# Graph attention over an 8192 by 8192 adjacency matrix: smaller pieces in row block 6, the check of the marks on the transposed tile, and a reordered tail

**Profiler page.** The page is one execution under the profiler, slowest core; times in us unless marked ns, Lnnn a source line. Parts: engine busy times, 40 slices in busy tenths (PEclk is TensorE's granted clock), DMA queues, the critical chain, the costliest instruction groups (busy, mean ns, idle before and its releaser), DMA issues.

```text
span 685.1 us, 23351 instructions
## 1 busy us (share of the span) xinstructions
PE 621.2 (91%) x10470; PEld 614.6 (90%) x10470; DVE 589.9 (86%) x963; ACT 569.3 (83%) x597; POOL 274.5 (40%) x326
## 2 busy tenths in 40 slices
PE   4798769999999999999989999899889999999990
PEld 4698769999999999999989999799889999999990
DVE  3689999789988999999968898688877899798987
ACT  2697758899969996999949999599967999699950
POOL 4199972252334209932316113432126233431032
PEclk9999989999999999999999999999999999999995
DMA  8999999999999999999999999999999999999910
GB/s 167 107 109 109 108 108 97 107 109 108 109 119 109 108 110 118 108 109 110 109 119 108 108 109 117 110 110 109 108 119 108 110 109 107 119 107 107 90 25 18
DMA packets 44775, 72.87 MB, mean 106 GB/s; under 512 B 1664, under 2 KB 17024, under 8 KB 44672
## 3 DMA queue, kind: packets, MB, share of 16 engines
q0 software_dynamic: 40128, 67.11, 98.5%
q1 hardware_dynamic: 2336, 2.36, 1.1%
q10 hardware_dynamic: 2208, 1.87, 1.0%
HBM read 270.57 MB, written 2.10 MB: 398 GB/s over the span
## 4 chain that ended last, share of the span: by engine, by line
PE 62%; DMA 14%; DVE 10%; POOL 6%; issue 5%; ACT 2%; another core or an unknown queue 1%; ACTq 0%; DVEq 0%; POOLq 0%
PE acc L914 48%; DMA marks<-in_adj_dram 13%; PE turned L898 12%; DVE edges L658 3%; DVE edges L652 2%; DVE seen L684 2%; POOL tree L430 1%; POOL tree L432 1%; ACT signs L518 1%; PE acc L851 1%; DMA w_in<-in_L_gnn_W_dram 1%; POOL marks L378 1%; ACT raw L484 1%; POOL tree L410 0%
## 5 line engine op out<-in xcount | busy, mean ns | idle before, releaser
L518 ACT ACTIVATE signs<-f1row,f2huge 128x1024 fp8e4<-128x1024 f32 x512 | 539.3, 1146 | 21.1 <-DVE edges L652 19.3
L914 PE MATMUL acc<-parts,edges 128*128 128x130 f16 x8192 | 512.0, 221 | 6.2 <-DVE edges L652 3.2
L914 PEld LDWEIGHTS acc<-parts,edges 128*128 128x128 fp8e5 x8192 | 479.6, 98 | 7.7 <-DVE f1row L593 4.3
L652 DVE TENSOR_TENSOR edges<-turned,signs 128x512 int32<-128x512 int32 x256 | 175.7, 686 | 59.6 <-PE turned L898 51.8
L684 DVE TENSOR_TENSOR seen<-seen,marks 128x512 int32<-128x512 int32 x256 | 219.1, 856 | 0.3
L898 PE MATMUL turned<-ident,marks 128*128 128x128 bf16 x2048 | 157.4, 220 | 29.6 <-DVE edges L658 15.4
L658 DVE TENSOR_TENSOR edges<-turned,edges 128x512 int32<-128x512 int32 x256 | 174.6, 682 | 0.3
L378 POOL DMA_DIRECT2D marks<-in_adj_dram x76 | 58.4, 771 | 259.3 <-DVE seen L684 223.2
L898 PEld LDWEIGHTS turned<-ident,marks 128*128 128x128 bf16 x2048 | 125.6, 98 | 34.1 <-DVE edges L658 23.0
L484 ACT COPY raw<-acc 128x390 f32<-128x390 f32 (+1 forms) x48 | 18.3, 459 | 60.1 <-PE acc L914 59.2
L259 POOL TENSOR_TENSOR sums<-h,q 128x520 f32<-128x520 f32 (+1 forms) x15 | 17.8, 1189 | 16.2 <-DVE parts L264 16.2
(11 more groups left out here) (111 smaller groups left out, 212.8 us busy)
## 6 DMA issues: line engine op xcount, KB each, us to landing
marks<-in_adj_dram POOLq DMA_DIRECT2D x54, 1024.0 KB, 50.7
marks<-in_adj_dram POOLq DMA_DIRECT2D x18, 512.0 KB, 55.4
x_all<-in_x_dram SPq DMA_DIRECT2D x1, 2048.0 KB, 8.9
out_dram<-dev ACTq DMA_DIRECT2D x7, 256.0 KB, 10.6
marks<-in_adj_dram POOLq DMA_DIRECT2D x4, 256.0 KB, 58.4
out_dram<-dev SPq DMA_DIRECT2D x1, 256.0 KB, 2.6
w_in<-in_L_gnn_W_dram ACTq DMA_DIRECT2D x2, 16.0 KB, 5.4
a_in<-in_L_gnn_a_dram ACTq DMA_DIRECT2D x1, 0.5 KB, 6.8
```

The costliest lines, as they stand in the source:

```text
L518: nc.scalar.activation(signs8[:, d % 4, :, c], f1row[:, side], ACT.Relu, bias=f2huge[:, 2 * d + c:2 * d + c + 1], scale=HUGE, saturate=Fal ...
L652: nc.vector.tensor_tensor(pos32[:, d % 4], turned32[:, d % 2], signs32[:, d % 4], ALU.bitwise_and) \
L914: last = nc.tensor.matmul(at(kind, k), made[:, d % 4, P * k:P * k + P, c], parts[:, t, kind], start=(d == 0 and c == 0 and k == k0), stop= ...
```

**Timings so far.**

| what | value |
|---|---|
| time, median of 3 runs | 685.99 us (685.45 to 688.16) |
| the profiled execution: its time, its span | 686.93 us, 685.1 us |
| busy: TensorE, VectorE, ScalarE, GpSimd | 621.2, 589.9, 569.3, 274.5 us |
| the queue of the adj loads | 67.11 MB, 98.5% of the span |
| mean busy share of the DMA engines, 620 to 640, 640 to 650, 650 to 660, 660 to 670 us | 1.13, 0.97, 0.28, 0.01 |
| the chain that ended last, by engine | PE 62%, DMA 14%, DVE 10%, POOL 6%, issue 5%, ACT 2% |

**Computes.**

```python
h = x @ W                                   # x 8192 x 64, W 64 x 64
f1, f2 = h @ a[:64, 0], h @ a[64:, 0]
e = leaky_relu(f1[:, None] + f2[None, :], 0.01)
e = where(adj > 0, e, -1e12)                # adj 8192 x 8192 int32, 0 or 1
att = softmax(e, axis=1)
x = layernorm(x + elu(att @ h), axis=-1)    # 8192 x 64, f32
```

**Modification.** Row block 6 is loaded in single chunks, as row block 7 was. A look ORs the transposed tile in PSUM into `seen`, every pair at once, so a load no longer waits for looks. x is loaded in two halves, by two queues. For the last two pairs the products of the positive kind come first, then those of the negative kind; GpSimd adds and weighs the positive sums while VectorE does the negative ones, whole and not bank by bank. All bounds but that of the marks are judged by GpSimd in row block 4; that of the marks is summed over partitions by a product with a column of ones, and one VectorE operation sets the flag.

```diff
@@ pieces, landing @@
+            if s == S - 2:
+                return [(D * c, D) for c in range(CH)]
...
+            if s == S - 2:
+                return alone_loaded[2 + d0 // D][half], 16
@@ x: sync queue half 0, scalar queue half 1 @@
-            sp.dma_start(x_all[:].rearrange("p g e f -> p g (e f)"), x.rearrange("(g p e) f -> p g (e f)", p=P, e=HALF)) \
-                .then_inc(x_loaded, 16)
+            load_x(sp, 0)
...
+            load_x(act, 1)
@@ gpsimd, load @@
                     pool.wait_ge(turned_done, (s - 1) * ND + d0 + doubles)
-                    pool.wait_ge(seen_made, ((s - 1) * ND + (d0 + doubles + D - 1) // D * D) + 1)
@@ gpsimd @@
+            def verdict():
+
+                pool.wait_ge(bound_ready, 2)
+                nc.gpsimd.partition_all_reduce(bounds[:, 0:4], bound[:, 0:4], P, RMAX).then_inc(bounds_ready, 1)
+                pool.wait_ge(bounds_ready, 1)
+                link(nc.gpsimd.tensor_tensor(beyond[:, 0:1], bounds[:, 0:1], bounds[:, 1:2], ALU.add))
...
+                nc.gpsimd.tensor_scalar(beyond[:, 0:1], beyond[:, 0:1], -1.0, 1.0, ALU.mult, ALU.add).then_inc(verdict_ready, 1)
...
+                    if s == 4 and c == 7:
+                        verdict()
...
-            pool.wait_ge(bound_ready, 3)
-            nc.gpsimd.partition_all_reduce(bounds[:], bound[:], P, RMAX).then_inc(bounds_ready, 1)
...
+            pool.wait_ge(bank_out, AB)
+            pool.wait_ge(ab_ready, 1)
+            link(nc.gpsimd.tensor_tensor(sums[:, 0], raw[:, 0, :, 0:F1], raw[:, 0, :, F1:GC], ALU.add))
+            nc.gpsimd.tensor_tensor(sums[:, 0], sums[:, 0], ab[:, 0, (S - 1) * T:S * T].to_broadcast([P, T, F1]), ALU.mult) \
+                .then_inc(last_high, 1)
@@ vector, look @@
-                nc.vector.tensor_tensor(both, both, marks32[:, c // 2, tiles, left:left + w], ALU.bitwise_or) \
-                    .then_inc(seen_made, 1)
+                nc.vector.tensor_tensor(seen[:], turned32[:, d % 2], seen[:], ALU.bitwise_or).then_inc(seen_made, 1)
@@ vector, one @@
+                        if last and d >= ND - 2:
+                            continue
                         with_sign(s, d)
+                        look(s, d)
+                        without_sign(s, d, s * ND + d)
@@ vector, the end @@
+            for d in (ND - 2, ND - 1):
+                with_sign(S - 1, d)
+                look(S - 1, d)
+            dve.wait_ge(edges_made, S * ND * 2 - 2)
+            for d in (ND - 2, ND - 1):
+                without_sign(S - 1, d, S * ND - 2)
             look_over()
...
-            for kind in range(2):
-                for b, (k0, k1) in enumerate(SPANS):
-                    dve.wait_ge(bank_out, AB * kind + b + 1)
...
+            dve.wait_ge(bank_out, 2 * AB)
+            link(nc.vector.tensor_tensor(sums[:, 1], raw[:, 1, :, 0:F1], raw[:, 1, :, F1:GC], ALU.add))
+            link(nc.vector.tensor_tensor(sums[:, 1], sums[:, 1], ab[:, 1, (S - 1) * T:S * T].to_broadcast([P, T, F1]), ALU.mult))
+            dve.wait_ge(last_high, 1)
...
+            dve.wait_ge(odd_summed, 1)
+            dve.wait_ge(verdict_ready, 1)
+            nc.vector.tensor_scalar(flag[0:1, :], f1wide[0:1, 0, 0:1], beyond[0:1, 0:1], 0.5, ALU.add, ALU.is_gt) \
+                .then_inc(flag_ready, 1)
@@ tensor, super_block @@
-                for d in range(ND):
+                for d in range(ND - 2 if last_one else ND):
...
+                if last_one:
+                    for step, (kind, made) in enumerate(((0, pos8), (0, pos8), (1, neg8), (1, neg8))):
+                        pe.wait_ge(edges_made, (s * ND + ND - 2) * 2 + step + 1)
+                        weighted(s, kind, made, ND - 2 + step % 2, None)
+                    pe.wait_ge(bound_ready, 3)
+                    nc.tensor.matmul(f1wide[0:1, 0, 0:1], bound[:, 4:5], h[:, 0, F:F1], start=True, stop=True).then_inc(odd_summed, 1)
```

More of the change, by code:

```diff
@@ L118, in gat_layer @@
         xT = parts[:].rearrange("p t k c -> p (t k c)")[:, 0:NB * F * 2].bitcast(F32)
-        x_loaded, w_loaded, a_loaded = sem("x_loaded"), sem("w_loaded"), sem("a_loaded")
+        w_loaded, a_loaded = sem("w_loaded"), sem("a_loaded")
+        x_loaded = [sem(f"x_loaded{half}") for half in range(2)]
         adj_loaded = [[sem(f"adj_loaded{m}{half}") for half in range(2)] for m in range(CH // 2)]
-        alone_loaded = [[sem(f"alone_loaded{c}{half}") for half in range(2)] for c in range(CH + 3)]
+        alone_loaded = [[sem(f"alone_loaded{c}{half}") for half in range(2)] for c in range(2 * CH + 3)]
         seen_made = sem("seen_made")
@@ L139, in gat_layer @@
         bank_done, bank_out = sem("bank_done"), sem("bank_out")
+        odd_summed, verdict_ready, last_high = sem("odd_summed"), sem("verdict_ready"), sem("last_high")
         x_lowered, last_below, last_exp = sem("x_lowered"), sem("last_below"), sem("last_exp")
@@ L224, in landing @@
             if s == S - 1:
-                return alone_loaded[2 + d0 // D + (d0 % D > 0)][half], 16
+                return alone_loaded[2 + CH + d0 // D + (d0 % D > 0)][half], 16
+            if s == S - 2:
+                return alone_loaded[2 + d0 // D][half], 16
             if s == 0 and d0 < 2 * D:
@@ L338, in where_needed, with load_x @@
                 general()
+        def load_x(eng, half):
+            gs = slice(S * half, S * half + S)
+            eng.dma_start(x_all[:, gs].rearrange("p g e f -> p g (e f)"),
+                          x.rearrange("(g p e) f -> p g (e f)", p=P, e=HALF)[:, gs]).then_inc(x_loaded[half], 16)
         block = ctx.enter_context(nc.Block())
@@ L421, in sum_of_h @@
                 nc.gpsimd.partition_all_reduce(hsum[:, 0], tree[:, 0], P, RADD).then_inc(hsum_ready, 1)
+            def verdict():
[3 more added lines that the diff above has]
+                link(nc.gpsimd.tensor_tensor(beyond[:, 0:1], bounds[:, 0:1], bounds[:, 1:2], ALU.add))
+                link(nc.gpsimd.tensor_scalar(beyond[:, 0:1], beyond[:, 0:1], LIMITS[0], None, ALU.is_le))
+                for limit, n, test in ((LIMITS[1], 2, ALU.is_le), (LIMITS[2], 2, ALU.is_ge), (LIMITS[3], 3, ALU.is_le)):
+                    link(nc.gpsimd.tensor_scalar(beyond[:, 1:2], bounds[:, n:n + 1], limit, None, test))
+                    link(nc.gpsimd.tensor_tensor(beyond[:, 0:1], beyond[:, 0:1], beyond[:, 1:2], ALU.mult))
+                nc.gpsimd.tensor_scalar(beyond[:, 0:1], beyond[:, 0:1], -1.0, 1.0, ALU.mult, ALU.add).then_inc(verdict_ready, 1)
             def sum_of_squares():
@@ L442, in _ @@
                     if s == S - 1 and c == 7:
-                        pool.wait_ge(x_loaded, 16)
+                        pool.wait_ge(x_loaded[1], 16)
                         rows = block_rows(s)
                         nc.gpsimd.tensor_scalar(rows, rows, -1.0, None, ALU.add).then_inc(x_lowered, 1)
+                    if s == 4 and c == 7:
+                        verdict()
                     if s and c == 0:
@@ L456, in _ @@
                         rows = block_rows(s - 1)
-                        pool.wait_ge(x_loaded, 16)
+                        pool.wait_ge(x_loaded[(s - 1) // (S // 2)], 16)
                         pool.wait_ge(above_ready, s)
@@ L653, in with_sign, with without_sign @@
                     .then_inc(edges_made, 1)
-            def without_sign(s, d):
-                dve.wait_ge(edges_made, (s * ND + d) * 2 + 1)
+            def without_sign(s, d, made):
+                dve.wait_ge(edges_made, made * 2 + 1)
                 nc.vector.tensor_tensor(neg32[:, d % 4], turned32[:, d % 2], pos32[:, d % 4], ALU.bitwise_xor) \
@@ L673, in linked, with look @@
                 dve.wait_ge(chain, value)
-            def look(n):
-                c, i = n // D % CH, n % D
+            def look(s, d):
+                n = s * ND + d
                 dve.wait_ge(seen_made, n + 1)
[L679 to L683, removed]
-                nc.vector.tensor_tensor(both, both, marks32[:, c // 2, tiles, left:left + w], ALU.bitwise_or) \
-                    .then_inc(seen_made, 1)
+                nc.vector.tensor_tensor(seen[:], turned32[:, d % 2], seen[:], ALU.bitwise_or).then_inc(seen_made, 1)
             def look_over():
@@ L697, in look_over @@
                     .then_inc(bound_ready, 1)
-            LATE, looked = 8, [0]
-            assert (ND - LATE) // 3 == LATE
             def one(s, first, last):
@@ L716, in one @@
                         d = c * D + i
+                        if last and d >= ND - 2:
+                            continue
                         with_sign(s, d)
+                        look(s, d)
+                        without_sign(s, d, s * ND + d)
                         if first and d == 0:
-                            without_sign(s, d)
                             dve.wait_ge(parts_ready[0], 1)
                             weigh(nc.vector, link, 0, 2, B).then_inc(parts_ready[0], 1)
[L722 to L728, removed]
                         if first and d == 3:
@@ L868, in _ @@
```

(10 more changed lines are left out.)

**Outcome.** New time over old: 0.9937, so faster.

The kernel takes 682.19 us after the change (682.1 to 682.59, 5 runs) and took 686.83 before (685.45 to 688.16, 5 runs, the first three of them the ones shown above). The medians differ by 4.6 us; the ratio is 0.9937, 95% interval 0.9921 to 0.9953, so 0.5 to 0.8% less. The forecast was 681.4 us. Three of its steps did not hold, though.

What follows compares the result with a forecast made beforehand. The end was taken as set by TensorE's last wait for a load and what it and the tail need from there. Sum: 2.3 + 0.5 + 1.9 - 0.1 = 4.6 us, 686.0 to 681.4 us; 8 in 10 between 678.0 and 684.6.

Steps and rivals of the forecast that it cites:

- Single chunks in row block 6: First piece of row block 6, at 512.9 us: half as large, it lands early, and TensorE's wait of about 2.3 us goes.
- The removed wait and the look bring nothing, the queues being full: Loads' removed wait brings nothing; the look's some 44 us less of VectorE lies nearly all where loads set the pace.
- x in halves off the path: Load of x in two halves: claimed to be off the path, with no term in the sum.
- The tail, 1.9 us less 0.1 for the flag: Tail: sum of both kinds starts near 669.1 us instead of 671.05, 1.9 us; the flag's operation gives back 0.1 us.
- Contention at the boundaries, 0.5 us: Two boundaries of row blocks after 512 us: only the look's saving on VectorE that falls there counts, 0.5 us.
- The strongest way against it: Half-width transfers slower through row block 6, loads 3 us late, TensorE waits in the last block; only tail's gain left, 685 us.

**Why the prediction was right in its sum and wrong in three of its steps.**

The main cause of the 4.6 us: the loads of adj come earlier, and with smaller pieces TensorE follows them to the end. It now waits for loads up to 643 us, 4.2 us in the last row block, where before its last wait for a load ended at 513 us. With the look, the load of x and the pieces of row block 6 put back, and only the reordered tail and the new flag kept, the kernel took 686.34 us against 682.19: 4.15 us for the side of the loads. With only the tail put back it took 683.44 us, so without the new tail the side of the loads still gives 3.4 of the 4.6 us (683.44 against 686.83). The tail is the smaller part, 1.25 us by that last run (683.44 against 682.19).

How much earlier the loads come depends on the execution. A load that TensorE waits for in every trace was there at 492.47 us before and at 489.97 after, 2.5 us. But the one traced execution before is one in which the queue ran dry. In three traces with look and x as before (with single chunks alone, with tail and flag alone, with look and x undone), all of short executions and with less or no dry time, the load was there at 490.67 to 491.06 us, 0.7 to 1.1 us later than after the change.

- **Single chunks in row block 6, 2.3 us.** The step was that the wait at the first piece, 2.3 us, goes whole, as nothing waits for a load after it. The wait went, but five new ones, 4.2 us together, stand in row block 7, up to 643 us. With pieces of two chunks put back alone the changed kernel took 682.42 us, 0.2 more; with single chunks alone added to the kernel before it took 685.06, against 686.46; and beside the new tail, with look and x as before, they made 684.22 us of 686.34. So the term was worth 0.2 us beside early loads and 1.4 to 2.1 beside late ones. The rows were also misread in one point: both waits, 4.1 us, were placed in the last two row blocks, and the one that ended at 492.47 us lies in row block 5. The sum did not use it. A removed wait is worth what the next limit leaves of it, and this one was read from a trace whose loads were to move.
- **The removed wait and the look bring nothing, the queues being full.** Half of that held. The page puts 223.2 us of GpSimd's idle time in front of its loads down to looks, and yet, with the look and this wait put back alone, the changed kernel took 682.59 us, only 0.4 more; nor did a wait for looks stand in front of the load that came late, at 108.47 us. But the queues were not full: the page's own bandwidth row for the kernel before falls to 97 GB/s in one slice (103 to 120 us), and the DMA share to 0.41 in 108 to 110 us. Nearly all of the look's 44 us of VectorE were off the path, as forecast; what could lie on it was what the look did to GpSimd. Its 42 large products in the first row block took 51.6 us beside the look in SBUF and 45.8 beside the look in PSUM, and GpSimd also issues the loads: those of 108.47 us went out at 99.29. With the kernel before left as it was and only GpSimd's sum of h moved behind these loads, it took 685.63 us instead of 686.82.
- **x in halves off the path.** It was not. W landed sooner, and GpSimd, which waits for W ahead of its first load, began 0.9 us earlier (6.97 instead of 7.83 us). With x in one piece again the changed kernel took 683.13 us, 0.9 more; with x and look both put back 684.22, 2.0 more. That this is more than 0.4 and 0.9 would fit that either of the two alone gets the loads of row block 1 out in time; with ten runs over 3.0 us it is not clear of the noise.
- **The tail, 1.9 us less 0.1 for the flag.** The mechanism was right and the size was off: 1.25 us instead of 1.8. The sum of both kinds begins 2.80 us behind the last products, where it was 4.00 before and should have been 2.1. ScalarE's last copies end 0.9 us behind the products and not 0.6; VectorE's first addition took 1.00 us instead of 0.70, as GpSimd's ran beside it; and the flag cost nothing (3.87 us from the sum of both kinds to the last addition of rows, before and after).
- **Contention at the boundaries, 0.5 us.** No run isolates it. From 500 us on TensorE stood 1.8 us for VectorE in three waits before and 0.7 in one after. But with single chunks alone, the look untouched, it was 0.8 in two, so 1.0 of this is not the look's; and in the last row block the loads would have taken up what was won.
- **The strongest way against it**, loads 3 us late through smaller pieces in row block 6: it didn't come. From 440 to 500 us, while that block's loads are under way, the engines moved 108 GB/s with single chunks and 109 with pieces of two. With pieces of two chunks the last products ended at 663.55 us and with single chunks at 664.01, 0.5 us in single traces.

That the sum came near, 681.4 against 682.19 us and a gain of 4.6 us as measured, is luck: the terms missed in both directions. Single chunks were too large by 2.1 us and the tail by 0.55, and the earlier loads were left out, 2.0 us by the run with look and x put back. With these three put right the sum is 4.0 us. Put in one after the other, tail and flag, then single chunks, then look and x, the parts gave 0.5, 2.1 and 2.0 us (686.83, 686.34, 684.22, 682.19); taken out of the changed kernel one at a time, the tail gave 1.25, single chunks 0.2, the look 0.4 and x 0.9. The parts are not additive, and the medians of the kernels with late loads are uncertain by some tenths of a us or more, so no closer account is given.

In the first row block of the kernel before GpSimd's products and VectorE's looks slowed each other: between 58 and 65 us products of one shape took 1.05 us in places and 1.50 in others, and two looks in a row 1.5 each, where a look takes 0.68 in the last row block. The Trainium skill, SBUF — State Buffer, section "Who interferes with whom", gives a reason: a VectorE instruction with two inputs in SBUF contends with a GpSimd instruction that reads SBUF, as its second input comes through the read interface that both share. This case's traces agree: the three products of GpSimd took 1282, 1214 and 1184 ns at the mean beside looks with two SBUF inputs, and 1150, 1058 and 1061 beside looks with one.

The Trainium skill, DMA: Bandwidth & Descriptors, section "Rules for kernel authors", says that spreading transfers over the issuing engines does not help bandwidth. The traces do not contradict it: in 20 to 40 us the engines moved 108 GB/s before and 109 after. What x in halves changed was when a small transfer beside it, W, had landed: 5.4 us after its issue at the median before, 4.8 after.

**What to carry to other kernels.**

When the loads are busy all the time, look for the slices in which they are not: one dip in the page's bandwidth row cost 1.2 us here, and the look's 44 us of VectorE, put back alone, 0.4. On an engine that both computes and issues transfers, slow computing means late transfers; ahead of a long computation, let it issue what it can. And before a wait is counted as gain, ask whether what ended it moves too, and what stands next behind it: here one wait of 2.3 us was worth 0.2 to about 2 us, by how early the loads were.

**What was unexpected of the hardware.**

- Moving one operand of VectorE's look from SBUF to PSUM made GpSimd's products beside it 0.12 to 0.16 us shorter each at the mean, 5.8 us in all (51.6 to 45.8); with the look in SBUF put back they took 51.3.
- Kernels whose loads come late also spread their times. Of the five with both the look in SBUF and x in one piece, four (the one before, and those with single chunks alone, with tail and flag alone, with look and x undone) ranged over 2.4 to 4.4 us, in ten runs or more each; the fifth, the one before with its sum of h moved, over 1.1 in ten. The changed kernel and those with one of look, x and pieces put back ranged over 0.4 to 0.7, in 4 or 5 runs each. With the tail put back eight of nine times lay within 0.7 us, and one 1.3 us above them. That a queue which runs dry in some executions and not in others makes the spread is an inference: one execution of each kernel was traced.
- GpSimd stood idle for 7.3 to 9.6 us ahead of the reduction over partitions that ends the sum of h, in all ten traces, and issued no load meanwhile. The profile does not show what it waited for.
- The first loads were issued at 6.87 to 6.97 us in the four traces with x in halves, and at 7.36 to 7.84 in the six with x in one piece.
